# Attention stage: scores of two heads at once for the maxima, stacks by way of DRAM, weighted sums cut at three quarters of the columns

## Chip, cores and metric

One Trainium2 chip, one of its cores. The metric is device time in microseconds (us) of one execution. TensorE is PE, VectorE DVE, ScalarE ACT, GpSimd POOL, SyncE SP; SP issues the DMAs spoken of here. L12 is line 12 of the kernel before.

## The reference

Eight layers are applied to a residual stream of 8 batches x 512 tokens x 128 channels. The layer that changes is a self-attention without a mask, with 16 heads of 8 channels, whose result is added to the stream:

```python
q = (x @ Wq.T).reshape(N, S, H, hd).transpose(0, 2, 1, 3)      # H = 16, hd = 8, S = 512
k = (x @ Wk.T).reshape(N, S, H, hd).transpose(0, 2, 1, 3)
v = (x @ Wv.T).reshape(N, S, H, hd).transpose(0, 2, 1, 3)
energy = jnp.einsum('nhqd,nhkd->nhqk', q, k)
attn = jax.nn.softmax(energy / jnp.sqrt(jnp.float32(hd)), axis=3)
out = jnp.einsum('nhql,nhld->nhqd', attn, v)
```

## The kernel before

Eight stages follow each other: a recurrent layer, a mixture of experts, this attention, another mixture, and four more. The attention stage works in rounds, one per batch, and is a pipeline of three roles: in a round, batch `new` is projected and laid out, batch `now` has the maxima of its scores taken, and batch `former` gets its softmax and its weighted sums. The first round (`new` alone) lies in the stage ahead; then come a round without `former` (from 330 us), seven full rounds of some 57 us, and a last one with `former` alone (from 771 us), beside which the next mixture's front work is done slot by slot (`front.until`). The program order on each engine is written out by hand; engines meet at counted semaphores.

A round has 16 slots. Head dimension 8 would use 8 of PE's 128 rows, and bf16 is too coarse for the scores, so q and k are each split into three bf16 parts (high on ACT, `highs`; middle and low on POOL) and the nine products of parts are stacked on rows 0 to 71 of `qs` and `ks` (9 x 8 dims), with rows 72 to 74 for a shift. The stacks are filled by SP's DMAs, per half (8 heads) 18 of 64 KB from the tile `part` and one of zeros from `nothing` onto the shift rows (`stack`, L1305, L1307). They are double buffered by the batch's parity; the upper halves get their constants once (`heads_fill`).

In slot n of `now`, PE makes the four 128x512 score tiles of head n (`scores`, L1041), each into one of three PSUM banks, and DVE reduces each to 128 row maxima (`maxima`, L1204). After 8 heads the maxima are turned by PE (`turn_maxima`, slots 12 and 2), negated and split into three bf16 parts (ACT L1144, DVE L1211 `rest_of_maxima` after slot 13, POOL L1263 and L1265), and SP copies the parts to the shift rows with three DMAs (`lower`, L1314). In a slot of `former`, PE makes four shifted score tiles, one for each of four heads (`shifted_scores`, L1049, full 128 rows, three PSUM banks), which wait at slots 0 and 8 for `lower`. ACT takes exp of each (L1157), and the weighted sums of the slot before (`weighted_sums`, L1058) follow as 8 matmuls of 512 columns, four heads side by side in strips of 32 columns of PE, in two passes. Every fourth slot a group of four heads is complete: ACT copies the sums (L1175), PE turns them (`turn_sums`, L1072), DVE divides and adds them to the stream (`add_sums`, L1219 to L1222). The order in a full slot is score, shifted, score, shifted, score, shifted, sums of the slot before, score, shifted.

At slot 5 the projections of `new` take two places in the ring of the three score banks (`take_qk`, L1027), and DVE subtracts the high parts from them (`rests`, L1192). SP's order in a round is `lower` of `former`'s half 1, `stack` of half 0, `lower` of `now`'s half 0, `stack` of half 1.

Of the kernel before, what the change touches and what calls it, by code (L numbers as in the profile page):

```python
# [26 lines left out]
P = 128  # L27
# [968 lines left out]
def ring(b, n):  # L996

    item = b[1] * RING + 2 + n
    return item, 2 + item % SCORE_BANKS


def score_place(slot, tile, with_qk):
    n = slot * TILES + tile
    if slot >= TAKE_V:
        n += 1
    return n + 2 if slot >= TAKE_QK and with_qk else n


def heads_fill(act, m, f):


    wide = [HALF_ROWS, f.qs_words.shape[1]]
    act.activation(f.qs_words[P - HALF_ROWS:P, :], m.zeros[P - HALF_ROWS:P, 0:1].to_broadcast(wide), ACT.Copy).then_inc(f.stack_cleared, 1)
    act.activation(f.ks_words[P - HALF_ROWS:P, :], m.pair[P - HALF_ROWS:P, 0:1].to_broadcast(wide), ACT.Copy).then_inc(f.stack_cleared, 1)


def heads_tensor(pe, nc, m, s, f, stage):
# [4 lines left out]
    def take_qk(new, now):  # L1022
        xt_ready(pe, s, new, stage)
        for n, w in ((0, f.wq), (1, f.wk)):
            value, bank = ring(now, QK + n) if now else (n, 2 + n)
            pe.wait_ge(f.ring_read, value + 1)
            pe.matmul(m.bank[bank][:, :], w[:, :], m.xt[:, new[1] % 2, 1:S + 1], start=True, stop=True).then_inc(f.ring_made, 1)  # L1027

    def take_v(now):
        value, bank = ring(now, TAKE_V * TILES)  # L1030
# [4 lines left out]
        last.then_inc(f.ring_made, 1)  # L1035
# [41 lines left out]
    def body(new, now, former):  # L1077
        for slot in range(SLOTS):
# [39 lines left out]
        if former:  # L1118
            weighted_sums(former, SLOTS - 1)
# [8 lines left out]
def heads_scalar(act, nc, m, s, f, stage):  # L1128
    credit(act, f.out_kept, 1)

    def highs(new, now):
        if new[1]:
            for half in range(2):
                act.wait_ge(f.stacked[half], count(new, STACKS, 0))
# [1376 lines left out]
```

## Time and profile before

| | |
|---|---|
| time, median of 3 runs | 2112.41 us (2110.9 to 2114.93) |
| the profiled execution | 2111.25 us, span 2109.3 us |
| attention stage, from its first score matmul to the last round's end | 330 to some 816 us of the span |

The page of the profile gives each engine's busy share of the span; the span runs from the first to the last instruction, and some 2 us of the execution lie outside it. The stages have different limits, so the shares of the whole tell little of this stage; the views below are cut to it. In a timeline a line has the start, the length, the engine, the line of the kernel, the operation with what it writes and reads, a count of neighbours taken together, and in brackets the engine's idle time before it and what ended that.

### The profile page before, as it was taken

How to read it: one execution, taken by the hardware profiler on the slowest of the kernel's cores; microseconds unless marked ns; L12 is line 12 of the kernel's file. 1: busy time of each engine (PE TensorE's matmuls, PEld its weight loads, DVE VectorE, ACT ScalarE, POOL GpSimd, SP SyncE). 2: the span in 40 equal slices, each digit the busy share in tenths (PEclk: the TensorE clock that was granted, in tenths of full speed). 3: DMA queues.
4: the chain of work that ended last, by engine and by line, in shares of the span. 5: the costliest groups of instructions: out<-in, count | busy, mean ns of one | idle time of the engine just before them, and what ended most of it. 6: DMA issues, size and time to landing. Idle time of an engine off the chain costs nothing. (4 is left out here: it accounts for less than half of the span.)

```text
span 2109.3 us, 28392 instructions
## 1 busy us (share of the span) xinstructions
PE 1612.4 (76%) x8402; PEld 946.6 (45%) x8402; DVE 1602.5 (76%) x3270; ACT 1067.1 (51%) x2018; POOL 1079.6 (51%) x907
## 2 busy tenths in 40 slices
PE   5635976999999996975555874897898898883791
PEld 2224971233333333973444872443444344343791
DVE  6986457888888873545886675899999989997564
ACT  4441661566666774645862553544544544530461
POOL 5644771222221113682317775666666666675776
PEclk9665996999999997996876987999899899995896
DMA  9803224333333301223003541000000000000463
GB/s 268 114 0 45 79 87 67 43 44 41 42 45 47 48 2 36 65 78 84 0 1 104 145 130 26 0 1 0 1 1 0 0 0 0 0 1 23 124 166 101
DMA packets 150619, 108.69 MB, mean 52 GB/s; under 512 B 16744, under 2 KB 141936, under 8 KB 150352
## 3 DMA queue, kind: packets, MB, share of 16 engines
q1 hardware_dynamic: 137296, 80.00, 18.7%
q0 software_dynamic: 13184, 27.06, 4.2%
q8 instruction: 60, 0.98, 0.2%
q14 instruction: 79, 0.65, 0.1%
HBM read 42.97 MB, written 44.38 MB: 41 GB/s over the span
## 5 line engine op out<-in xcount | busy, mean ns | idle before, releaser
L1845 POOL TENSOR_TENSOR m_hc<-m_state,bc 128x512 f32<-128x512 f32 x256 | 353.1, 1381 | 206.1 <-DVE m_state L1779 206.1
L1204 DVE TENSOR_REDUCE maxima<-banks 128x1 f32<-128x512 f32 x512 | 320.2, 682 | 33.0 <-PE banks L1041 31.9
L1779 DVE TENSOR_TENSOR_SCAN m_state<-banks,m_drive 128x512 f32<-128x512 f32 x256 | 311.2, 1216 | 25.8 <-ACT banks L1704 23.9
L1157 ACT ACTIVATE h_p<-banks 128x512 f32<-128x512 f32 x512 | 274.4, 597 | 110.2 <-PE banks L1049 108.5
L1704 ACT ACTIVATE banks<-banks,rates 128x512 f32<-128x512 f32 x256 | 168.6, 661 | 304.4 <-PE banks L1541 303.7
L429 ACT ACTIVATE hid<-banks,slot 128x128 f32<-128x128 f32 x708 | 211.4, 367 | 139.2 <-PE banks L348 138.3
L348 PE MATMUL banks<-xt,slot 128*128 128x128 f32 x1416 | 216.8, 290 | 23.2 <-issue 19.1
L1041 PE MATMUL banks<-ks,qs 128*128 128x512 bf16 x512 | 205.4, 404 | 35.3 <-DMA qs<-nothing 22.2
L356 PE MATMUL banks<-slot,hid 128*128 128x128 f32 x1416 | 204.9, 280 | 0.0
L618 DVE TENSOR_TENSOR ys<-banks,slot 128x128 f32<-128x128 f32 x262 | 76.4, 291 | 168.2 <-PE banks L356 162.0
L348 PEld LDWEIGHTS banks<-xt,slot 128*128 128x128 f32 x1416 | 189.3, 202 | 32.0 <-issue 28.3
L1049 PE MATMUL banks<-qs,ks 128*128 128x512 bf16 x512 | 190.5, 381 | 3.1 <-DMA qs<-h_less 1.4
L1532 PE MATMUL banks<-high,choose 128*128 128x512 f32 x256 | 143.3, 560 | 55.9 <-DVE m_drive L1773 31.7
L356 PEld LDWEIGHTS banks<-slot,hid 128*128 128x128 f32 x1416 | 184.4, 197 | 0.0
L1773 DVE TENSOR_TENSOR m_drive<-banks,bc 128x512 f32<-128x512 f32 x256 | 172.4, 673 | 9.3 <-PE banks L1533 8.9
L1263 POOL TENSOR_TENSOR h_less<-less_rest,zeros 8x512 bf16<-8x512 f32 x16 | 16.5, 1030 | 312.4 <-DVE less_rest L1211 312.4
L1540 PE MATMUL banks<-high,choose 128*128 128x512 f32 x256 | 121.5, 475 | 41.6 <-DVE m_state L1779 40.0
L753 POOL DMA_INDIRECT yg<-sorted_y,front2index x128 | 128.0, 1000 | 41.9 <-issue 40.0
L1041 PEld LDWEIGHTS banks<-ks,qs 128*128 128x128 bf16 x512 | 50.0, 98 | 216.6 <-DVE maxima L1204 157.4
L1058 PE MATMUL banks<-h_p,h_v 128*32 128x512 f32 x1024 | 136.4, 605 | 5.7 <-ACT h_p L1157 5.5
L1532 PEld LDWEIGHTS banks<-high,choose 128*128 128x128 f32 x256 | 51.1, 200 | 166.5 <-DVE m_drive L1773 103.4
L760 POOL DMA_INDIRECT home<-ys,home x92 | 109.1, 1186 | 29.5 <-issue 22.1
(626 smaller groups left out, 3120.6 us busy)
## 6 DMA issues: line engine op xcount, KB each, us to landing
xg<-sorted_x SPq DMA_DIRECT2D x38, 256.0 KB
sorted_y<-ys SPq DMA_DIRECT2D x38, 256.0 KB, 2.5
qs<-part SPq DMA_DIRECT2D x144, 64.0 KB
ks<-part SPq DMA_DIRECT2D x144, 64.0 KB
sorted_x<-zeros SPq DMA_DIRECT2D x3, 1984.0 KB, 12.8
xg<-rows SPq DMA_DIRECT2D x20, 258.0 KB
t1w<-in_t1w SPq DMA_DIRECT2D x16, 256.0 KB, 5.5
yg<-home SPq DMA_DIRECT2D x16, 256.0 KB, 3.9
```

What stands on the lines that cost most here:

```text
L348: last = pe.matmul(m.bank[2 + g % 3][:, n * P:(n + 1) * P], f.slot[:, g % SLOT_RING, n * P:(n + 1) * P], x, start=True, stop=True)
L356: last = pe.matmul(m.bank[5 + g % 3][:, 0:P], f.hid[:, g % 3, n, :], f.slot[:, g % SLOT_RING, (NB + n) * P:(NB + n + 1) * P], start=n == 0 ...
L429: act.activation(f.hid[:, g % 3, n, :], m.bank[2 + g % 3][:, n * P:(n + 1) * P], f.func, bias=bias).then_inc(f.hidden, 1)
L1041: pe.matmul(m.bank[bank][:, :], f.qs[:, h, head, tile * P:(tile + 1) * P], f.ks[:, h, head, :], start=True, stop=True).then_inc(f.ring_mad ...
L1049: pe.matmul(m.bank[5 + item % SHIFTED_BANKS][:, :], f.ks[:, h, head, tile * P:(tile + 1) * P], f.qs[:, h, head, :], start=True, stop=True) ...
L1157: act.activation(f.p[:, slot % 2, j, :], m.bank[5 + item % SHIFTED_BANKS][:, :], ACT.Exp, scale=1.0 / math.sqrt(HD)).then_inc(f.exps, 1)
L1204: dve.reduce_max(f.maxima[:, tile, head:head + 1], m.bank[bank][:, :], AX_X).then_inc(f.ring_read, 1)
L1532: pe.matmul(m.bank[4 + n % 2][:, :], chosen, f.high[:, h, 1, half, :], start=True, stop=False)
L1704: act.activation(m.bank[2 + n % 2][:, :], m.bank[2 + n % 2][:, :], ACT.Exp, scale=f.rates[:, col:col + 1]).then_inc(f.decays, 1)
L1773: dve.tensor_tensor(f.drive[:, n % 4, :], m.bank[4 + n % 2][:, :], f.bc[:, b[1] % 2, 0, :], ALU.mult).then_inc(f.driven, 1)
L1779: dve.tensor_tensor_scan(f.state[:, n % 4, :], m.bank[2 + n % 2][:, :], f.drive[:, n % 4, :], 0.0, ALU.mult, ALU.add).then_inc(f.states, 1)
L1845: pool.tensor_tensor(f.hc[:, n % 8, :], f.state[:, n % 4, :], f.bc[:, now[1] % 2, 1, :], ALU.mult).then_inc(f.weighed, 1)
```

## The change

Scores for the maxima: `scores` now makes, in each of two steps of a slot, the tiles of two heads (head k and head k+4 of the half), each from 64 rows only, one head on rows 0 to 63 and one on rows 64 to 127. So eight of the nine products enter the maxima. They go to two neighbouring banks, and DVE takes both with one reduce over 128 x 2 x 512. The ring has two such pairs (banks 2 to 5) instead of three banks, the q and k projections take one pair, and the shifted scores have two banks (6, 7) instead of three. The stacks of the second four heads of a half lie at the other end of the 128 rows.

Order on PE: per slot two shifted tiles, columns 0 to 383 of the weighted sums of the slot before, two shifted tiles, the two pairs of scores, columns 384 to 511 of the weighted sums.

Stacks: four DMAs of 256 KB per batch put the parts into a DRAM tensor (`stage_parts`), and 12 DMAs of 96 KB per half take 24 rows of 4 KB each from there; the source counts 3 copies of 8 rows. The tile `nothing` goes. `lower` has six DMAs of 4 KB instead of three of 8 KB. `heads_fill` has eight fills of 64x2048 words instead of two of 64x8192, of which the first batch waits for four. `add_sums` of the third group moves ahead of slot 15's maxima. Outside the attention stage one semaphore of the first stage is merged with another.

```diff
-PAIRS = [(i, j) for i in range(3) for j in range(3)]
-ONES = len(PAIRS) * HD
+QUARTER = HALF_HEADS // 2
+TRIPLE = 3 * HD
+STACK_ROWS = (0, P - 3 * TRIPLE)
+MAIN_ROWS = (0, HALF_ROWS)
+SHIFT_ROWS = (3 * TRIPLE, P - 3 * TRIPLE - 3)
+COPIES = 4
+FIRST_COPY = (1, 0)
 SLOTS = 16
-RING = 3 + SLOTS * TILES
-SCORE_BANKS = 3
-SHIFTED_BANKS = 3
+PER_SLOT = TILES // 2
+RING = 2 + SLOTS * PER_SLOT
+SCORE_PAIRS = 2
+SHIFTED_BANKS = 2
+SUMS_CUT = 3 * P
 TAKE_V = 2
 TAKE_QK = 5
-QK = TAKE_QK * TILES + 1
-STACKS = 16 * (2 * len(PAIRS) + 1)
+QK = TAKE_QK * PER_SLOT + 1
+STACKS = 16 * 2 * 2 * 3
+STAGED = 16 * COPIES
+LOWERS = 16 * 6
+FILLS = 4
...
-    item = b[1] * RING + 2 + n
-    return item, 2 + item % SCORE_BANKS
-def score_place(slot, tile, with_qk):
-    n = slot * TILES + tile
+    item = b[1] * RING + 1 + n
+    return item, 2 + 2 * (item % SCORE_PAIRS)
...
+def score_heads(slot, n):
+    half, k = slot // HALF_HEADS, slot % HALF_HEADS // 2
+    return half * HALF_HEADS + k, slot % 2 * PER_SLOT + n
...
-    def scores(now, head, tile, with_qk):
-        value, bank = ring(now, score_place(head, tile, with_qk))
+    def scores(now, slot, n, with_qk):
+        value, bank = ring(now, score_place(slot, n, with_qk))
+        head, tile = score_heads(slot, n)
         h = now[1] % 2
         pe.wait_ge(f.ring_read, value + 1)
-        pe.matmul(m.bank[bank][:, :], f.qs[:, h, head, tile * P:(tile + 1) * P], f.ks[:, h, head, :],
-                  start=True, stop=True).then_inc(f.ring_made, 1)
+        for odd in range(2):
+            rows_of, at = slice(MAIN_ROWS[odd], MAIN_ROWS[odd] + HALF_ROWS), head + odd * QUARTER
+            pe.matmul(m.bank[bank + odd][:, :], f.qs[rows_of, h, at, tile * P:(tile + 1) * P], f.ks[rows_of, h, at, :],
+                      start=True, stop=True).then_inc(f.ring_made, 1)
...
-        pe.matmul(m.bank[5 + item % SHIFTED_BANKS][:, :], f.ks[:, h, head, tile * P:(tile + 1) * P], f.qs[:, h, head, :],
+        pe.matmul(m.bank[6 + item % SHIFTED_BANKS][:, :], f.ks[:, h, head, tile * P:(tile + 1) * P], f.qs[:, h, head, :],
                   start=True, stop=True).then_inc(f.scored, 1)
-    def weighted_sums(b, slot):
+    def weighted_sums(b, slot, part):
         group, tile, h = slot // 4, slot % 4, b[1] % 2
-        if tile == 0:
-            pe.wait_ge(f.out_kept, count(b, 4, group + 1))
-        pe.wait_ge(f.exps, (b[1] * SLOTS + slot + 1) * 4)
+        columns = slice(0, SUMS_CUT) if part == 0 else slice(SUMS_CUT, S)
+        if part == 0:
+            if tile == 0:
+                pe.wait_ge(f.out_kept, count(b, 4, group + 1))
+            pe.wait_ge(f.exps, (b[1] * SLOTS + slot + 1) * 4)
         for j in range(4):
-            last = pe.matmul(m.bank[1][32 * j:32 * j + 32, :], f.v[:, h, tile, 4 * group + j, :], f.p[:, slot % 2, j, :],
-                             start=tile == 0, stop=tile == 3)
-        last.then_inc(f.summed, 1)
+            last = pe.matmul(m.bank[1][32 * j:32 * j + 32, columns], f.v[:, h, tile, 4 * group + j, :], f.p[:, slot % 2, j, columns],
+                             start=tile == 0 and part == 0, stop=tile == 3 and part == 1)
+        if part == 1:
+            last.then_inc(f.summed, 1)
...
-            for tile in range(TILES):
-                if now:
-                    scores(now, slot, tile, bool(new))
-                if former and tile == 0 and slot % HALF_HEADS == 0:
-                    pe.wait_ge(f.lowered[slot // HALF_HEADS], count(former, 48, 48))
-                if former:
-                    shifted_scores(former, slot, tile)
-                if former and slot and tile == 2:
-                    weighted_sums(former, slot - 1)
+            if former:
+                if slot % HALF_HEADS == 0:
+                    pe.wait_ge(f.lowered[slot // HALF_HEADS], count(former, LOWERS, LOWERS))
+                shifted_scores(former, slot, 0)
+                shifted_scores(former, slot, 1)
+                if slot:
+                    weighted_sums(former, slot - 1, 0)
+                shifted_scores(former, slot, 2)
+                shifted_scores(former, slot, 3)
+            if now:
+                for n in range(PER_SLOT):
+                    scores(now, slot, n, bool(new))
+            if former and slot:
+                weighted_sums(former, slot - 1, 1)
...
-    def maxima(now, head, with_qk):
-        for tile in range(TILES):
-            value, bank = ring(now, score_place(head, tile, with_qk))
-            dve.wait_ge(f.ring_made, value + 1)
-            dve.reduce_max(f.maxima[:, tile, head:head + 1], m.bank[bank][:, :], AX_X).then_inc(f.ring_read, 1)
-        if head % HALF_HEADS == HALF_HEADS - 1:
-            dve.wait_ge(f.ring_read, value + 1 + SCORE_BANKS)
+    def maxima(now, slot, with_qk):
+        for n in range(PER_SLOT):
+            value, bank = ring(now, score_place(slot, n, with_qk))
+            head, tile = score_heads(slot, n)
+            dve.wait_ge(f.ring_made, 2 * (value + 1))
+            dve.reduce_max(f.maxima[:, tile, head:head + QUARTER + 1:QUARTER], m.banks[:, bank:bank + 2, :], AX_X).then_inc(f.ring_read, 1)
+        if slot % HALF_HEADS == HALF_HEADS - 1:
+            dve.wait_ge(f.ring_read, value + 1 + SCORE_PAIRS)
...
+            if former and slot == 15:
+                add_sums(former, 2)
...
-            if former and slot in (7, 11, 15):
+            if former and slot in (7, 11):
...
+    def stage_parts(b):
+        high, other = count(b, 2, 2), count(b, 1, 1)
+        if b[1] >= 2:
+            for half in range(2):
+                sp.wait_ge(f.stacked[half], count(b, STACKS, -STACKS))
         for part, (made, value) in enumerate(((f.highs, high), (f.middles, other), (f.parted, other))):
             sp.wait_ge(made, value)
-            for pair, parts in enumerate(PAIRS):
-                for n, stacked in ((0, f.qs), (1, f.ks)):
-                    if parts[n] == part:
-                        if b[1] == 0 and (pair + 1) * HD > HALF_ROWS:
-                            sp.wait_ge(f.stack_cleared, 3)
-                        sp.dma_start(stacked[pair * HD:(pair + 1) * HD, h, heads, :],
-                                     f.part[rows_of, n, part, :]).then_inc(f.stacked[half], 16)
-        sp.dma_start(f.qs[ONES:ONES + 3, h, heads, :], f.nothing[0:3, :].unsqueeze(1).to_broadcast([3, HALF_HEADS, S])).then_inc(f.stacked[half], 16)
+            for copy in (part + 1, 0) if part == 2 else (part + 1,):
+                scratch, at = staging(b, 0, copy)
+                sp.dma_start(bass.AP(tensor=scratch, offset=at, ap=[[S, P], [COPIES * P * S, 2], [1, S]]),
+                             f.part[:, :, part, :]).then_inc(f.staged, 16)
+    def stack(b, half):
+        h = b[1] % 2
+        sp.wait_ge(f.scored, count(b, 4 * SLOTS, 2 * SLOTS * (half + 1)))
+        sp.wait_ge(f.staged, count(b, STAGED, STAGED))
+        if b[1] < 2:
+            sp.wait_ge(f.stack_cleared, FILLS * (b[1] + 1))
+        for odd in range(2):
+            heads, first = slice(half * HALF_HEADS + odd * QUARTER, half * HALF_HEADS + (odd + 1) * QUARTER), FIRST_COPY[odd]
+            for third in range(3):
+                row = STACK_ROWS[odd] + third * TRIPLE
+                within = (half * HALF_HEADS * HD + odd * QUARTER) * S
+                scratch, at = staging(b, 0, first + third)
+                sp.dma_start(f.qs[row:row + TRIPLE, h, heads, :],
+                             bass.AP(tensor=scratch, offset=at + within, ap=[[0, 3], [HALF_HEADS * S, HD], [1, QUARTER * S]])).then_inc(f.stacked[half], 16)
+                scratch, at = staging(b, 1, first)
+                sp.dma_start(f.ks[row:row + TRIPLE, h, heads, :],
+                             bass.AP(tensor=scratch, offset=at + within, ap=[[P * S, 3], [HALF_HEADS * S, HD], [1, QUARTER * S]])).then_inc(f.stacked[half], 16)
     def lower(b, half):
         h, heads = b[1] % 2, slice(half * HALF_HEADS, (half + 1) * HALF_HEADS)
         sp.wait_ge(f.less_parted, count(b, 2, half + 1))
         for part in range(3):
-            sp.dma_start(f.qs[ONES + part:ONES + part + 1, h, heads, :], f.less[:, part, :]).then_inc(f.lowered[half], 16)
+            for odd in range(2):
+                row, of = SHIFT_ROWS[odd] + part, slice(odd * QUARTER, (odd + 1) * QUARTER)
+                sp.dma_start(f.qs[row:row + 1, h, heads.start + of.start:heads.start + of.stop, :], f.less[of, part, :]).then_inc(f.lowered[half], 16)
...
+            stage_parts(new)
```

## Rows read from the trace of the kernel before

**Rows 1.** The page: busy time of each engine, share of the span, instructions.

```profile
PE 1612.4 (76%) x8402; PEld 946.6 (45%) x8402; DVE 1602.5 (76%) x3270; ACT 1067.1 (51%) x2018; POOL 1079.6 (51%) x907
```

**Rows 2.** Windows: busy us of PE, PEld, DVE, ACT, POOL; clock; DMA share; GB/s.

```profile
497.00:554.00 57.00, 53.29 (x299) 17.62 (x298) 47.53 (x91) 38.80 (x74) 11.62 (x10) 1.00 0.35 44
608.00:614.00 6.00, 6.00 (x37) 2.13 (x36) 5.36 (x10) 4.03 (x8) 0.00 (x0) 1.00 0.57 69
20.00:30.00 10.00, 9.31 (x23) 4.12 (x22) 7.43 (x14) 4.64 (x7) 5.93 (x6) 1.00 1.15 348
```

**Rows 3.** Groups by line, 556 to 612 us: busy us, mean ns, idle before.

```profile
L1204 DVE TENSOR_REDUCE maxima<-banks 128x1 f32<-128x512 f32 x64 | 40.1, 682 | 3.8 <-PE banks L1041 3.6
L1157 ACT ACTIVATE h_p<-banks 128x512 f32<-128x512 f32 x63 | 33.9, 596 | 14.7 <-PE banks L1049 14.7
...
L1222 DVE TENSOR_TENSOR x<-h_mean,x 128x128 f32<-128x128 f32 x4 | 1.2, 292 | 0.1
```

**Rows 4.** Timeline of PE, 566 to 606 us: slots and the round's end.

```profile
568.14 0.39 PE L1041 MATMUL banks<-ks,qs 128*128 128x512 bf16 x1 [0.21 <-DVE rest L1192]
...
592.82 0.38 PE L1041 MATMUL banks<-ks,qs 128*128 128x512 bf16 x1
...
593.90 0.38 PE L1049 MATMUL banks<-qs,ks 128*128 128x512 bf16 x1
594.21 1.07 PE L1058 MATMUL banks<-h_p,h_v 128*32 128x512 f32 x8
595.20 0.39 PE L1041 MATMUL banks<-ks,qs 128*128 128x512 bf16 x1
...
597.03 1.06 PE L1058 MATMUL banks<-h_p,h_v 128*32 128x512 f32 x8
...
598.91 0.38 PE L1041 MATMUL banks<-ks,qs 128*128 128x512 bf16 x1
...
602.59 1.07 PE L1058 MATMUL banks<-h_p,h_v 128*32 128x512 f32 x8 [0.69 <-ACT h_p L1157]
...
604.93 0.38 PE L1041 MATMUL banks<-ks,qs 128*128 128x512 bf16 x1
```

**Rows 5.** Timeline of PE, 1346 to 1354 us: matmuls of 8 rows.

```profile
1348.11 0.40 PE L1541 MATMUL banks<-low,choose 128*128 128x512 f32 x1
1348.44 1.12 PE L1593 MATMUL banks<-dt,w_delta 8*128 8x512 f32 x2
```

**Rows 6.** Timelines of the engines, 370 to 600 us: the way to the shift rows.

```profile
596.24 0.67 DVE L1211 SCALAR_TENSOR_TENSOR less_rest<-banks,h_less 8x512 f32<-8x512 f32 x1
...
599.27 2.08 SPq L1314 DMA_DIRECT2D qs<-h_less  x3
...
373.69 2.07 SPq L1314 DMA_DIRECT2D qs<-h_less  x3
...
377.07 0.61 PE L1049 MATMUL banks<-qs,ks 128*128 128x512 bf16 x1 [1.42 <-DMA qs<-h_less]
```

**Rows 7.** Timelines of SP and PE, 309 to 332 us: the first stack.

```profile
313.75 0.81 SPq L1305 DMA_DIRECT2D qs<-part  x1
...
330.09 2.05 PE L1041 MATMUL banks<-ks,qs 128*128 128x512 bf16 x4 [22.17 <-DMA qs<-nothing]
```

**Rows 8.** The page's DMA issues: KB each, us to landing.

```profile
sorted_y<-ys SPq DMA_DIRECT2D x38, 256.0 KB, 2.5
```

**Rows 9.** Timeline of SP, 556 to 592 us: a later stack's first transfer.

```profile
577.18 0.65 SPq L1305 DMA_DIRECT2D qs<-part  x1
```

**Rows 10.** Timelines of PE, POOL and DVE, 798 to 832 us: the last round.

```profile
801.35 1.06 PE L1058 MATMUL banks<-h_p,h_v 128*32 128x512 f32 x8
...
803.76 0.64 PE L1058 MATMUL banks<-h_p,h_v 128*32 128x512 f32 x4
...
807.15 1.06 POOL L734 DMA_INDIRECT rows<-front1xn,front1index  x1 [20.50 <-DVE front1index L567]
...
830.87 1.37 DVE L485 TENSOR_SCALAR 3_1xn<-x,3_1mean,3_1rstd 128x128 f32<-128x128 f32 x5 [5.90 <-POOL 3_1rstd L720]
```

More of the change, by code:

```diff
@@ L983, with score_place @@
 HALF_HEADS = NHEADS // 2
-PAIRS = [(i, j) for i in range(3) for j in range(3)]
-ONES = len(PAIRS) * HD
-SLOTS = 16
-RING = 3 + SLOTS * TILES
-SCORE_BANKS = 3
-SHIFTED_BANKS = 3
+QUARTER = HALF_HEADS // 2
[5 more added lines that the diff above has]
+FIRST_COPY = (1, 0)
+SLOTS = 16
+PER_SLOT = TILES // 2
[3 more added lines that the diff above has]
+SUMS_CUT = 3 * P
 TAKE_V = 2
 TAKE_QK = 5
-QK = TAKE_QK * TILES + 1
-STACKS = 16 * (2 * len(PAIRS) + 1)
+QK = TAKE_QK * PER_SLOT + 1
[3 more added lines that the diff above has]
+FILLS = 4
 def ring(b, n):
-    item = b[1] * RING + 2 + n
-    return item, 2 + item % SCORE_BANKS
-def score_place(slot, tile, with_qk):
-    n = slot * TILES + tile
+    item = b[1] * RING + 1 + n
+    return item, 2 + 2 * (item % SCORE_PAIRS)
+def score_place(slot, n, with_qk):
+    n += slot * PER_SLOT
     if slot >= TAKE_V:
         n += 1
-    return n + 2 if slot >= TAKE_QK and with_qk else n
+    return n + 1 if slot >= TAKE_QK and with_qk else n
+def score_heads(slot, n):
+    half, k = slot // HALF_HEADS, slot % HALF_HEADS // 2
+    return half * HALF_HEADS + k, slot % 2 * PER_SLOT + n
 def heads_fill(act, m, f):
-    wide = [HALF_ROWS, f.qs_words.shape[1]]
-    act.activation(f.qs_words[P - HALF_ROWS:P, :], m.zeros[P - HALF_ROWS:P, 0:1].to_broadcast(wide), ACT.Copy).then_inc(f.stack_cleared, 1)
-    act.activation(f.ks_words[P - HALF_ROWS:P, :], m.pair[P - HALF_ROWS:P, 0:1].to_broadcast(wide), ACT.Copy).then_inc(f.stack_cleared, 1)
+    upper, lower = slice(HALF_ROWS, P), slice(0, HALF_ROWS)
+    for h in range(2):
+        for words, value in ((f.qs_words, m.zeros), (f.ks_words, m.pair)):
+            for odd, part in enumerate((upper, lower)):
+                act.activation(words[part, h, :, odd, :], value[part, 0:1].unsqueeze(2).to_broadcast([HALF_ROWS, 2, QUARTER * S // 2]),
+                               ACT.Copy).then_inc(f.stack_cleared, 1)
 def heads_tensor(pe, nc, m, s, f, stage):
@@ L1023, in take_qk @@
         xt_ready(pe, s, new, stage)
+        value, bank = ring(now, QK) if now else (0, 2)
+        pe.wait_ge(f.ring_read, value + 1)
         for n, w in ((0, f.wq), (1, f.wk)):
-            value, bank = ring(now, QK + n) if now else (n, 2 + n)
-            pe.wait_ge(f.ring_read, value + 1)
-            pe.matmul(m.bank[bank][:, :], w[:, :], m.xt[:, new[1] % 2, 1:S + 1], start=True, stop=True).then_inc(f.ring_made, 1)
+            pe.matmul(m.bank[bank + n][:, :], w[:, :], m.xt[:, new[1] % 2, 1:S + 1], start=True, stop=True).then_inc(f.ring_made, 1)
     def take_v(now):
-        value, bank = ring(now, TAKE_V * TILES)
+        value, bank = ring(now, TAKE_V * PER_SLOT)
         xt = m.xt[:, now[1] % 2, 1:S + 1]
@@ L1132, in highs @@
         if new[1]:
-            for half in range(2):
-                act.wait_ge(f.stacked[half], count(new, STACKS, 0))
+            act.wait_ge(f.staged, count(new, STAGED, 0))
+        value, bank = ring(now, QK) if now else (0, 2)
         for n in range(2):
-            value, bank = ring(now, QK + n) if now else (n, 2 + n)
-            act.wait_ge(f.ring_made, value + 1)
-            act.activation(f.part[:, n, 0, :], m.bank[bank][:, :], ACT.Copy).then_inc(f.highs, 1)
+            act.wait_ge(f.ring_made, 2 * value + n + 1)
+            act.activation(f.part[:, n, 0, :], m.bank[bank + n][:, :], ACT.Copy).then_inc(f.highs, 1)
     def minus_maxima(b, half):
@@ L1274, in body @@
         if new:
[L1275 to L1276 removed]
+            value = ring(now, QK + 1)[0] if now else 1
+            pool.wait_ge(f.ring_read, value + SCORE_PAIRS)
             pool.tensor_tensor(f.part[:, :, 1, :], f.rest[:, :, :], m.zeros[:, 0:1].unsqueeze(2).to_broadcast([P, 2, S]), ALU.add).then_inc(f.middles, 1)
@@ L1290, in heads_sync, with staging @@
 def heads_sync(sp, nc, m, s, f, stage):
-    def stack(b, half):
-        h, heads = b[1] % 2, slice(half * HALF_HEADS, (half + 1) * HALF_HEADS)
-        free, high, other = count(b, 4 * SLOTS, 2 * SLOTS * (half + 1)), count(b, 2, 2), count(b, 1, 1)
-        sp.wait_ge(f.scored, free)
-        rows_of = slice(half * HALF_HEADS * HD, (half + 1) * HALF_HEADS * HD)
+    def staging(b, n, copy):
+        return f.parts, ((b[1] % 2 * 2 + n) * COPIES + copy) * P * S
+    def stage_parts(b):
[3 more added lines that the diff above has]
+                sp.wait_ge(f.stacked[half], count(b, STACKS, -STACKS))
@@ L1931, in rwkv_memory @@
         sem("rwkv_" + n) for n in "less less_pool exps below logs inverses steps".split())
-    f.maxima, f.tops, f.sums, f.scaled, f.decay_exp, f.mixes, f.prepared = (
-        sem("rwkv_" + n) for n in "maxima tops sums scaled decay_exp mixes prepared".split())
+    f.maxima, f.tops, f.sums, f.scaled, f.decay_exp, f.mixes = (
+        sem("rwkv_" + n) for n in "maxima tops sums scaled decay_exp mixes".split())
     f.terms, f.ahead_steps, f.k_kept, f.vr_kept = (sem("rwkv_" + n) for n in "terms ahead_steps k_kept vr_kept".split())
```

42 lines of the change are left out of this document (21 added, 21 removed).

## Prediction

> **What bounds the kernel now.** The page's busy line [rows 1] names no bound: PE and DVE are both at 76% of a span of unlike stages. So I cut windows to the attention stage, first one round (first of [rows 2]): of 57.00 us PE is busy 53.29, DVE 47.53, ACT 38.80, the granted clock is 1.00 and the DMAs are busy 0.35 of the time. PE sets the round. The groups by line [rows 3] say the same: the 64 reduces waited 3.6 us in all for PE and the exps 14.7. Then PE's timeline [rows 4]: from sums to sums, 594.21 to 597.03, a plain slot takes 2.82 us, and five matmuls of 512 columns, 592.82 to 593.90, lie 0.216 apart. From the last of them to the strips of 32 columns it is 0.31, so about 0.10 for the change of shape; the two passes of strips and the way back are 0.99, that is 0.86 for four rounds of columns of 0.216 and some 0.10 again. (594.21's eight matmuls are two passes of f32 over four strips that run together, each taken here as 0.43.) What ends the round is a tail: the last slot's sums at 602.59 waited 0.69 for its exps, and the next round begins at 604.93, 2.34 later.
>
> **The change part by part.**
>
> *A plain slot.* Four shifted tiles at 0.216 are 0.86, the sums 0.86, and two pairs 0.43 if the two row halves run beside each other as the four strips do: 2.15. Between them the shape now changes five times instead of twice. The strips' change costs 0.10; the change to 64 rows is in no row, and the nearest is one to 8 rows [rows 5], 0.33 from 1348.11 to 1348.44 where 0.216 would be plain. With 0.10 for all five it is 2.65. Two banks for the shifted tiles instead of three make the fourth wait for the second exp, some 0.05 to 0.09, so 2.74: 0.08 less than before. Below: 2.54, if the two changes to 64 rows and back are free; above: 2.84, if each costs 0.15. I take 2.74, as the one row with few rows shows 0.10. DVE is no bound: a slot's 40.1 / 16 = 2.5 us of reduces [rows 3] reads the same columns in half as many instructions, so it does not grow; nor is ACT with four exps of 596 ns. For slots 0 to 14 this saves 15 x 0.08 = 1.2 us.
>
> The page TensorEngine Tiling (Array Packing) of the Trainium skill, section Tiling Modes, says that a change of tiling mode drains TensorE, while tiles of one mode run independently. The trace agrees with the drain for the strips: 0.31 instead of 0.216. By that rule the five changes are paid each slot, as taken above.
>
> *The tail.* Before, slot 15 begins at 598.91, its sums at 602.59. Now the four shifted tiles come early in the slot, its fourth exp is done some 2.8 after the slot's start, the sums start at 2.85 and the round ends at 2.85 + 2.34 = 5.19 instead of 6.02: 0.8 saved. Two halves of the sums cost one more change, 0.10, inside the bounds (0.4 to 0.8).
>
> *The projections' slot.* Before, q and k held two of three banks and the scores waited twice for `rests` (0.21 at 568.14, and 0.17 once more) [rows 4]. Now one pair is held and one stays for the scores. I take 0.5 saved, with 0 and 1.0 as ends.
>
> *The way to the shift rows.* This is where the change loses. Before, slot 13 begins at 592.82, `less_rest` at 596.24, SP's first copy at 599.27 (3.03 later, with two POOL operations between), and three copies take 2.08 to issue [rows 6]. At the start of the second round PE waited for exactly this, and began 377.07 - (373.69 + 2.07) = 1.31 after the last issue ended. In a steady round the rows are there at 599.27 + 2.08 + 1.3 = 602.65, before the 604.93 at which PE comes: 2.3 us to spare. Now, in slot 13, the pairs come after the shifted tiles, at 1.9; the first pair is ready at 2.3 and two reduces of at most 1.2 (two old ones of 0.60: 40.1 us hold 64 that overlap a little) end at 4.7. Add 3.0 to SP's first copy, six copies at 0.69 = 4.15, and 1.3 to land: 13.2 after the slot's start. PE is through slots 13 and 14 (2.74 each, the turned sums 0.44 in slot 14: without them 598.91 would come at 597.03 + 0.99 + 0.45) and slot 15 with its tail (5.19) at 11.1. Since the shifted tiles are now first in slot 0, the whole of PE stands: about 2.1 us a round. Bounds: 0 if six small copies issue in the time of three, 2.7 if the slot is 2.54 and PE comes earlier. The copies are at the same 0.65 to 0.69 whether 8 or 64 KB [rows 6, 9], so I take 2.1. Behind that wait on PE stand the scores of `now`, hence DVE; nothing hides it.
>
> A round: -1.2 - 0.8 - 0.5 + 2.1 = -0.4 us. Seven starts: -3 us. The round without `former` is paced by DVE; its 32 wide reduces save up to 2.6 and its six copies lose 2.1: I take -0.5.
>
> *The first stack.* Before, SP is free at 313.75 and the first scores run at 330.09 [rows 7], 16.3 us for 19 DMAs and 1.18 MB. Now four staging DMAs come first, 0.82 each: the last is issued from 316.2 and lands about 2.5 later, as a 256 KB store does [rows 8], at 318.7. Then 1.18 MB come back from DRAM. Below: twelve issues of 0.65 and 1.3 to land, 9.1, which would be 327.8 (-2.3). Above: the mean 44 GB/s of a round (first of [rows 2]), 27 us, which gives 345.6 (+15.5). The stacks' own rate while they run is 69 GB/s (second of [rows 2]): 17.1 + 1.3 = 18.4, so 337.1, +7. I take that. The eight fills cover the same words as the two did, and the first stack waits for half of them, so no longer than before. In later rounds the staging stands in SP's order ahead of half 0's stack, which cannot begin before 577.2 [rows 9] as it waits for the former batch's scores; the projections are through PE by 568.14 [rows 4], nine us before, so four issues of 0.8 are hidden. From 577.2 twelve issues of 0.65 end at 585, long before SP has to issue `lower` at 600, and 18 us of transfer end at 595, before 604.9. If that cover went, each us late would stop PE for one, at the same place as the shift rows.
>
> The page DMA: Bandwidth & Descriptors of the Trainium skill, section Why a DMA increments its semaphore by 16 and not by 1, says that a DMA issued by hardware queue uses as many engines, up to 16, as divide the slowest dimension of both its sides. The new source counts 3 and the target 24, which would be three engines. By the fastest row, 348 GB/s with all 16 busy (third of [rows 2]), three make an estimated 65 GB/s and the half stack 18.1 us: +7 as well. What a slower pace would do is rival C.
>
> *The last round.* A slot there took 2.41 (801.35 to 803.76) [rows 10]: exp 0.60 after shifted tile, three banks. With two banks and more changes I estimate 2.6. Twelve such slots come before the scatter at 807.15, which waits for the front's index, and DVE later waits for POOL (5.90 at 830.87), so the delay is handed on: 12 x 0.2 = +2.5, between 0 and 5.
>
> *Moved at no cost.* `add_sums` of the third group, three operations of under 0.3 us (third of [rows 3]), goes ahead of slot 15's two reduces. It delays these by 0.9, to some 10.6 after slot 13's start; PE starts the next round at 13.2, so nobody waits. The merged semaphore and ACT's earlier release of `part` (it waits for the staging instead of both stacks) move nothing that waits now.
>
> *Sum.* 7 - 0.5 - 3 + 2.5 = +6 on the profiled execution's 2111.25 (span 2109.3 and 1.95 around it). That execution is 1.2 below the median of the runs, 2112.4, so on the median the sum is 2118.5, and the times below are on that scale.
>
> **The rivals.**
>
> *A. The rounds do not stop at the shift rows.* If the six copies land within 11.1 us of slot 13's start, each round loses 2.1 less, 7 x 2.1 = 14.7: 2103.8, faster than before. It needs copies that issue at half the price, or maxima 2 us earlier. For it: before, the same way had 2.3 us to spare, and SP, POOL and DVE do nothing else on it that the rows show as a wait. Against it: the copies double, and the pairs come later in their slot. It decides where the way is 2.1 us shorter than I make it.
>
> *B. The row halves do not run beside each other.* Then a slot has 0.43 more: 15 x 0.43 = 6.5 a round, of which PE's later arrival at the shift rows gives back 0.9; 7 x 5.6 = 39, so 2158. For it: no row shows two row halves together. Against it: four column strips do run together, and different banks take the results.
>
> *C. The transfers from DRAM are slower than 69 GB/s.* The start pays every us. Rounds pay too once half a stack takes over 604.9 - 577.2 = 27.7 us, that is below 43 GB/s. At 40 GB/s, 29.5 us and 1.3: the start has +12.4 more, and each round has some 2 behind the 2.1 that it already waits, part of it shared, so up to 7: 2131 to 2138. For it: few rows per transfer with a repeated source. Against it: 4 KB pieces where the old ones had 1 KB.
>
> **How the numbers follow.** The forecast, 0.55, has its own range 2110 to 2128: the start from 0 to 11, a round from -1.1 to +0.8, the last round 0 to 5, not all at one end. Free changes to 64 rows (slot 2.54: 15 x 0.2 = 3.0 saved, 0.6 given back at the shift rows) would make a round -2.8 and the time about 2102; as the nearest row speaks against it, only 0.04 of the forecast's chance lies there. A has 0.25, with 2096 to 2112, B 0.08, C 0.12. No change is within 0.2%, 4.2 us, which is about what a measurement can tell: 2108.2 to 2116.6. The forecast gives 0.04 faster, 0.15 same, 0.36 slower; A gives 0.20 and 0.05; B and C are slower. Together 0.24, 0.20 and 0.56. The range leaves out B and some of A and C: 2100 to 2137.
>
> **What would show it.** PE's timeline of a round: sums part one to the next slot's at 2.74; a wait for the shift rows of about 2 us ahead of the first shifted tile of every round; first scores near 337; six copies issued over some 4.15 us from SP. The spacing of the pairs' matmuls tells B, DMA share and rate between 319 and 337 tell C, no wait at the round's start tells A. The prediction is wrong if a plain slot is below 2.5 or above 2.9, if PE does not wait at the round's start, or if the stack's return takes under 12 or over 25 us.

## The result, and the profile after

The changed kernel takes 2138.38 us (median of 4, 2137.12 to 2140.62) beside 2113.07 of the kernel before: 25.3 us more, a ratio of 1.0116 with the interval 1.0101 to 1.0131. Slower was forecast; the size was not, and the time lies 1.4 us above the range.

Instructions that both kernels have can be laid side by side by their starts, and the difference read along the span. It is -1.9 us in the stage ahead (295 to 301 us), +5.9 at its first scores (330.09 and 335.99), +11.3 at the first full round's projection of v (382.94 and 394.23, weight load included), +18.8 at the last full round's (724.20 and 743.00), and +26.7 once the last round is over (+26.5 at its last turned sums, +26.7 from 850 us on); the later stages give back 0.7. So the losses are 7.8 us at the start, 5.4 by the first full round, 7.5 in six rounds (58.1 instead of 56.88 each), and 7.9 from there to the last round's end.

The windows of the changed kernel, with the columns of [rows 2]: a round, the first stack's transfer, and 3 us after a round's start.

```profile
497.00:554.00 57.00, 51.26 (x406) 16.10 (x411) 43.81 (x58) 38.82 (x72) 10.82 (x10) 0.97 0.17 62
318.00:336.00 18.00, 0.01 (x2) 0.04 (x3) 3.64 (x2) 4.37 (x3) 3.30 (x4) 0.50 0.17 68
562.70:565.70 3.00, 2.95 (x8) 0.47 (x8) 1.17 (x2) 1.82 (x4) 0.00 (x0) 0.50 0.18 72
```

PE is busy 51.26 of 57 us, less than before (53.29), and the clock is 0.97: somewhere in the round PE stands, and somewhere it runs slow. The third window shows where: right behind the round's start it has 0.50, that is 1.2 GHz instead of 2.4. Its timeline over a round's end and start (to be held against [rows 4]), from slot 13 on, with the SP line of the copies to the shift rows (against [rows 6]):

```profile
606.92 0.60 PE L1070 MATMUL banks<-qs,ks 128*128 128x512 bf16 x2
...
614.80 3.74 SPq L1364 DMA_DIRECT2D qs<-h_less  x6
...
618.02 0.63 PE L1096 MATMUL banks<-ident,h_o 128*128 128x128 f32 x4 [0.81 <-ACT h_o L1204]
619.75 0.59 PE L1070 MATMUL banks<-qs,ks 128*128 128x512 bf16 x2 [1.10 <-issue]
620.87 1.09 PE L1070 MATMUL banks<-qs,ks 128*128 128x512 bf16 x2 [0.53 <-ACT h_p L1186]
621.90 1.04 PE L1062 MATMUL banks<-ks,qs 64*128 64x512 bf16 x4
622.87 1.03 PE L1070 MATMUL banks<-qs,ks 128*128 128x512 bf16 x2
```

The turned sums are through at 618.02 + 0.46 = 618.5 (0.46 is what they take where nothing waits behind them, in the next section's first rows), and the first shifted tiles start at 619.75: a stop of 1.26 us. The profile puts 1.10 of it down to "issue", that is to no releaser it knows; SP's sixth copy was issued until 618.54 and 1.21 later PE goes on, as it did after the wait for the copies in [rows 6] (1.31). Then the second two shifted tiles wait for the exps, and the four matmuls of 621.90 take 0.97 to the next line, where a pair of pairs later in the round takes 0.54. A plain slot of the same kernel:

```profile
585.18 0.61 PE L1070 MATMUL banks<-qs,ks 128*128 128x512 bf16 x2
585.72 0.85 PE L1081 MATMUL banks<-h_p,h_v 128*32 128x384 f32 x8
586.50 0.70 PE L1070 MATMUL banks<-qs,ks 128*128 128x512 bf16 x2
587.13 0.61 PE L1062 MATMUL banks<-ks,qs 64*128 64x512 bf16 x4
587.67 0.42 PE L1081 MATMUL banks<-h_p,h_v 128*32 128x128 f32 x8
588.02 0.66 PE L1096 MATMUL banks<-ident,h_o 128*128 128x128 f32 x4
```

It takes 2.84 us, 585.18 to 588.02, as much as before (2.82). The four score matmuls of 587.13 are done in 0.54, 0.43 of columns and 0.11 for the change of shape; one after another their columns would take 0.86, so the row halves run together. The start (against [rows 7]) and the first full round:

```profile
317.91 0.85 SPq L1351 DMA_DIRECT2D qs<-head_parts  x1
...
335.99 1.04 PE L1062 MATMUL banks<-ks,qs 64*128 64x512 bf16 x4 [29.65 <-DMA ks<-head_parts]
...
385.35 0.63 PE L1070 MATMUL banks<-qs,ks 128*128 128x512 bf16 x1 [4.83 <-DMA qs<-h_less]
...
385.64 1.28 ACT L1186 ACT_TABLE_LOAD   x1 [10.97 <-remote]
...
387.58 1.10 PE L1070 MATMUL banks<-qs,ks 128*128 128x512 bf16 x2 [1.60 <-ACT h_p L1186]
```

In the first full round PE stands 4.83 us for the copies (1.42 before, [rows 6]), and then 1.60 for ScalarE, which loads its table for exp only now. Before, the same load lay under PE's alternating scores:

```profile
377.76 1.28 ACT L1157 ACT_TABLE_LOAD   x1 [9.34 <-PE banks L1049]
```

The exps of the last round, ScalarE's timeline:

```profile
814.11 1.08 ACT L1186 ACTIVATE h_p<-banks 128x512 f32<-128x512 f32 x2 [0.49 <-PE banks L1070]
815.37 1.09 ACT L1186 ACTIVATE h_p<-banks 128x512 f32<-128x512 f32 x2 [0.17 <-PE banks L1070]
```

They come in twos with gaps between, waiting for PE. In the last round before the change seven ran in a line:

```profile
796.28 3.75 ACT L1157 ACTIVATE h_p<-banks 128x512 f32<-128x512 f32 x7
```

### The profile page after: what moved, and what is told of

Read it like the earlier page. It is cut to its first block and busy times, and to the rows that moved or that the text cites. A ratio compares the mean times of both kernels' runs of the same rounds, so it can differ in the third digit from the quotient of the medians.

```text
span 2135.3 us, 30090 instructions
## 1 busy us (share of the span) xinstructions
PE 1606.6 (75%) x9364; PEld 949.3 (44%) x9426; DVE 1583.5 (74%) x3014; ACT 1075.0 (50%) x2024; POOL 1080.1 (51%) x906
## 5 line engine op out<-in xcount | busy, mean ns | idle before, releaser
L1235 DVE TENSOR_REDUCE maxima<-banks 128x2 f32<-128x1024 f32 x256 | 300.3, 1218 | 89.1 <-PE banks L1062 88.3
L1070 PE MATMUL banks<-qs,ks 128*128 128x512 bf16 x450 | 158.1, 403 | 31.0 <-ACT h_p L1186 13.8
L1081 PE MATMUL banks<-h_p,h_v 128*32 128x384 f32 (+1 forms) x2048 | 164.0, 396 | 2.1 <-ACT h_o L1204 1.4
L1062 PE MATMUL banks<-ks,qs 64*128 64x512 bf16 x512 | 90.7, 420 | 47.1 <-DMA ks<-head_parts 29.6
L1070 PEld LDWEIGHTS banks<-qs,ks 128*128 128x128 bf16 x512 | 44.7, 98 | 154.9 <-ACT h_p L1186 133.7
## 6 DMA issues: line engine op xcount, KB each, us to landing
sorted_x<-zeros SPq DMA_DIRECT2D x3, 1984.0 KB, 12.8
```

The lines of the kernel that those rows point to most:

```text
L1070: pe.matmul(m.bank[6 + item % SHIFTED_BANKS][:, :], f.ks[:, h, head, tile * P:(tile + 1) * P], f.qs[:, h, head, :], start=True, stop=True) ...
L1081: last = pe.matmul(m.bank[1][32 * j:32 * j + 32, columns], f.v[:, h, tile, 4 * group + j, :], f.p[:, slot % 2, j, columns], start=tile == ...
L1235: dve.reduce_max(f.maxima[:, tile, head:head + QUARTER + 1:QUARTER], m.banks[:, bank:bank + 2, :], AX_X).then_inc(f.ring_read, 1)
```

## The experiments

Their times are given against the kernel before on the same chip; the changed kernel stands at +25.3. A stage between 1100 and 1300 us of the span, which none of them edits, is 3 to 4 us longer in some of these profiles, so a place is read where it lies, not from the span.

### Copies issued part by part

```diff
-        sp.wait_ge(f.less_parted, count(b, 2, half + 1))
-        for part in range(3):
+        for part, made in enumerate((f.less_highs, f.less_middles, f.less_parted)):
+            sp.wait_ge(made, count(b, 2, half + 1))
```

> The changed kernel, with SP issuing the copies to the shift rows part by part as each part is made (high part after ScalarE, middle after POOL's first operation, low after its second) instead of all six after the last part. The rows then land about 2.5 us earlier. Theory S (the stop of TensorE at each round's start, 1.26 us, and the half clock behind it, about 1.4 us, come from the late shift rows): the stop goes, the slow stretch behind it goes, the first full round starts some 2.5 us earlier: 8 x 2.6 + 2.5, about 2115 instead of 2138. Theory X (the exps of slot 0 pace the round's start, the rows are a bystander): under 4 us gained, 2134 or more, and a wait for ScalarE in the place of the one for the rows. Theory C (only the stop itself counts; the low clock has another cause): 8 x 1.26 + 2.5, about 2126.

2120.18 us, +7.1, ratio 1.0029 (1.0016 to 1.0042): 18 us of the 25 are gone. PE at a round's start in this kernel:

```profile
553.56 0.63 PE L1096 MATMUL banks<-ident,h_o 128*128 128x128 f32 x4 [0.81 <-ACT h_o L1204]
554.02 0.59 PE L1070 MATMUL banks<-qs,ks 128*128 128x512 bf16 x2
555.15 0.88 PE L1070 MATMUL banks<-qs,ks 128*128 128x512 bf16 x2 [0.53 <-ACT h_p L1186]
555.96 0.61 PE L1062 MATMUL banks<-ks,qs 64*128 64x512 bf16 x4
```

No stop, and the scores at 555.96 take 0.54 to the next line: no low clock. A round is 55.77 us, 2.3 less than the changed kernel's and 1.1 less than before the change. Theory X allowed under 4 us and falls, though the wait of 0.53 for the exps stays; C's 2126 is too high. S holds for the rounds in its mechanism, at 2.3 us each where it said 2.6, and its 2115 is 5 too low. The first full round is 2.3 earlier too, but still 3.1 late against before.

### Scores ahead of the wait, and a matmul to fill it

```diff
+            if now and former and slot == 0:
+                for n in range(PER_SLOT):
+                    scores(now, slot, n, bool(new))
             if former:
                 if slot % HALF_HEADS == 0:
                     pe.wait_ge(f.lowered[slot // HALF_HEADS], count(former, LOWERS, LOWERS))
...
-            if now:
+            if now and not (former and slot == 0):
```

> The changed kernel, with slot 0's two pairs of scores ahead of the wait for the shift rows instead of behind the shifted tiles. Theory S: the four matmuls (0.54 us) fill part of the stop and let VectorE begin 3 us earlier, so its wait ahead of the projection of v (0.78) goes: 8 x (0.54 + 0.78), about 2127; if the shorter gap also keeps the clock up, 8 x 2.7, about 2117. Theory X (exps pace the start): 0.54 at most a round, 2134 to 2138. A rival on the other side: the shifted tiles come 0.54 later and the exps with them, so nothing is gained.

2131.35, +18.3: 7 us gained, between what S (2127 or 2117) and X (2134 and more) forecast. The second of these two adds, ahead of the same wait:

```diff
+                if slot == 0 and now and former[1]:
+                    for _ in range(1):
+                        pe.matmul(m.bank[6][:, :], f.wv[:, :], m.xt[:, now[1] % 2, 1:S + 1], start=True, stop=True)
```

> The changed kernel, with one f32 matmul of 512 columns (0.86 us, its result is not used) on TensorE ahead of the wait for the shift rows in each round's start but the first full one's. Theory C1 (TensorE's idle gap lets the granted clock fall to half): no low clock after the start of rounds 3 to 8, each some 1.4 us shorter, about 2129. Theory C2 (the clock falls for another reason, or the gap that is left is enough): the low stretch stays, time as the changed kernel's, 2138 plus or minus 2.

2131.11, +18.1. PE at a round's start, of the kernel with the filling matmul:

```profile
559.36 1.02 PE L1114 MATMUL banks<-xt,h_wv 128*128 128x512 f32 x2
560.57 0.61 PE L1070 MATMUL banks<-qs,ks 128*128 128x512 bf16 x2 [0.19 <-DMA qs<-h_less]
561.71 0.88 PE L1070 MATMUL banks<-qs,ks 128*128 128x512 bf16 x2 [0.53 <-ACT h_p L1189]
562.52 0.61 PE L1062 MATMUL banks<-ks,qs 64*128 64x512 bf16 x4
```

This matmul does no work that counts, and what is left of the wait now has its releaser's name, the copies. Yet a round falls from 58.07 to 57.0: the low clock behind the start is gone (0.54 from the scores at 562.52 to the next line, and a granted clock of 1.00 from 561.7 to 564.7), while the first shifted tiles come 1.21 after the turned sums as before. So C1 holds: PE's own gap brings the clock down, and that is worth 1.05 us a round, nearly as much as the stop. With the scores ahead a round is 56.92. There 0.52 of the wait is left and the clock stays up too, but the wait of 0.78 for VectorE at the projection of v, which S wanted gone, is still there.

### Stack DMAs by dimension, then copy

```diff
-                             bass.AP(tensor=scratch, offset=at + within, ap=[[0, 3], [HALF_HEADS * S, HD], [1, QUARTER * S]])).then_inc(f.stacked[half], 16)
+                             bass.AP(tensor=scratch, offset=at + within, ap=[[HALF_HEADS * S, HD], [0, 3], [1, QUARTER * S]])).then_inc(f.stacked[half], 16)
...
-                             bass.AP(tensor=scratch, offset=at + within, ap=[[P * S, 3], [HALF_HEADS * S, HD], [1, QUARTER * S]])).then_inc(f.stacked[half], 16)
+                             bass.AP(tensor=scratch, offset=at + within, ap=[[HALF_HEADS * S, HD], [P * S, 3], [1, QUARTER * S]])).then_inc(f.stacked[half], 16)
```

> The changed kernel, with the 24 rows of each stack DMA ordered by dimension and then by copy (source counts 8 x 3 instead of 3 x 8); the products that the maxima leave out change with it. Theory E (a source that counts 3 puts the transfer on three engines, and this paces the first stack: 17.7 us from the first issue to the first scores): now eight engines, the transfer is paced by its twelve issues of 0.72, the first scores come near 328 instead of 336, and the time is 2130 to 2131. Theory M (DRAM and descriptor latency pace it): less than 2 us gained, 2136 to 2139.

2133.85, +20.8: 4.5 gained. The window of the transfer:

```profile
317.00:334.00 17.00, 2.06 (x8) 0.37 (x8) 7.36 (x9) 6.17 (x4) 3.30 (x4) 0.50 0.40 125
```

SP's first stack DMA and the first scores in PE's timeline:

```profile
319.06 0.80 SPq L1351 DMA_DIRECT2D qs<-head_parts  x1
...
330.44 1.03 PE L1062 MATMUL banks<-ks,qs 64*128 64x512 bf16 x4 [23.29 <-DMA ks<-head_parts]
```

In the changed kernel 0.17 of 16 engines, that is 2.7, move 68 GB/s; here 0.40, or 6.4, move 125. From the first stack DMA's issue (319.06 here) the first scores come 11.4 us later instead of 18.1. E holds in its mechanism; the scores come at 330.4 and not at 328, the time is 3 above E's 2131, and the rounds are as in the changed kernel. By the rule of the Trainium skill in DMA: Bandwidth & Descriptors, Why a DMA increments its semaphore by 16 and not by 1, the slowest dimensions of 3 and 24 give three engines, and of 8 and 24 eight. The shares, 2.7 and 6.4, lie just below these.

### Both edits

> The changed kernel with both edits: copies to the shift rows issued part by part, and the stack DMAs' rows ordered by dimension and then by copy. Theory S+E (late shift rows and three engines are two separate losses): the gains add, 18 us and 6.7 us (the first scores' move), about 2113 to 2114, the time of the kernel before. A rival (faster stack transfers run into the copies' time on SP's queue or on the shared engines, or the first stack's gain is lost in the round without `former`): 2117 or more.

2113.2, -1.1, ratio 0.9995 (0.9984 to 1.0005): the gains add (26.4, beside 18.2 and 4.5 of the single edits), and the change costs nothing any more. First scores come at 330.1, rounds are 55.76, and the last round still loses 5 us: the difference to the kernel before goes from -4.2 at the turned sums ahead of it to +1.1 at its own last ones. (From 850 us on it is -0.1.)

### More edits at once

> The kernel of both edits with four more: slot 0's scores ahead of the wait, ScalarE's table of exp loaded by a small exp in the round without `former` (1.28 us stood ahead of the first full round's exps), whole sums in the last round, whose slots are 2.6 instead of 2.41, and whole sums in each round's tail. Expected if these places hold what the trace shows: -1.3 for the table and -1 for the scores in the first full round, some -3.5 in the last round, -1 in the tails: about 2107, under the kernel before. A rival (scores ahead of the shifted tiles put the exps 0.5 later in a round that no longer stops): 7 x 0.5 given back, about 2111. No change if the last round is paced by its exps alone: 2110.

2115.77, +1.5, not 2107. The rival was right: a round is 56.32 instead of 55.76, so scores ahead of the shifted tiles cost 0.55 where nothing stops. The whole sums of the tail have no part in that: from slot 15's scores to the turned sums it takes as long as without them (546.20 to 549.01, and 543.71 to 546.52). The first full round gained 1.1, from 51.53 to 50.46, and the last round nothing by whole sums: the difference grows there by 6.0, without them by 5.3. One kernel held too many edits; what each was worth has to be read from its own place.

### Undivided sums

```diff
-SUMS_CUT = 3 * P
+SUMS_CUT = S
...
-            if former and slot:
-                weighted_sums(former, slot - 1, 1)
...
```

> The changed kernel with the copies issued part by part, and the weighted sums undivided: all 512 columns between the second and the third shifted tile. Theory D (the division costs its change of shape and shortens nothing: 0.78 + 0.36 for the two parts against 0.99): a plain slot 2.69 instead of 2.84, 7 x 15 x 0.15 = 16 less than with the copies alone (2120): about 2104. Theory W (the division is what lets the exps keep up: undivided sums put the third and fourth exp 0.2 later, and the next slot's sums wait for them): no gain, 2118 or more, with a wait of the sums for ScalarE.

2112.13, -2.2, with the copies part by part: 8 us less than with these alone, half of what D said. A round is 54.67 instead of 55.77. PE's timeline has both theories in it:

```profile
541.22 1.07 PE L1081 MATMUL banks<-h_p,h_v 128*32 128x512 f32 x8
542.21 0.66 PE L1070 MATMUL banks<-qs,ks 128*128 128x512 bf16 x2
542.81 0.61 PE L1062 MATMUL banks<-ks,qs 64*128 64x512 bf16 x4
543.78 0.39 PE L1070 MATMUL banks<-qs,ks 128*128 128x512 bf16 x1 [0.37 <-ACT h_p L1183]
...
549.86 1.06 PE L1081 MATMUL banks<-h_p,h_v 128*32 128x512 f32 x8 [0.42 <-ACT h_p L1183]
```

The sums take 0.99 where the two parts took 0.78 and 0.35, but now PE waits for exps in some slots. The division loses more than the exps give back.

### Six copies in the kernel before

```diff
...
-            sp.dma_start(f.qs[ONES + part:ONES + part + 1, h, heads, :], f.less[:, part, :]).then_inc(f.lowered[half], 16)
+            for q in range(2):
+                four = slice(4 * q, 4 * q + 4)
+                sp.dma_start(f.qs[ONES + part:ONES + part + 1, h, heads.start + 4 * q:heads.start + 4 * q + 4, :], f.less[four, part, :]).then_inc(f.lowered[half], 16)
```

> The kernel before with six copies of 4 KB to the shift rows instead of three of 8 KB. Theory P (the stop comes from the copies and from the pairs' later place in their slot together; before, 2.3 us were to spare and three more copies take 1.9): no stop in the steady rounds, only the first full round and the last pay some 2 us: 2113 to 2118. Theory Q (six copies alone make each round stop): 7 x 1 and the low clock behind it, 2122 or more.

2118.38, +4.1, ratio 1.0021 (1.0010 to 1.0032). Rows of PE at the first full round and at a steady one:

```profile
382.89 0.61 PE L1049 MATMUL banks<-qs,ks 128*128 128x512 bf16 x1 [3.97 <-DMA qs<-h_less]
...
612.77 0.38 PE L1041 MATMUL banks<-ks,qs 128*128 128x512 bf16 x1
612.99 0.38 PE L1049 MATMUL banks<-qs,ks 128*128 128x512 bf16 x1
```

The first full round waits 3.97 instead of 1.42; the steady ones do not wait at the shift rows at all, since the old order had 2.3 us to spare. P holds there: the steady rounds' stop needs the copies and the new order together, the first full round's needs the copies alone. The time is 0.4 above P's range, as the copies also cost elsewhere: in three of the six steady rounds the stack that SP issues behind them is so late that ScalarE waits at the projections (2.41 at 460.47, put down to the zeros of `nothing`), and the round is 0.6 to 0.9 longer.

### The last round alone

```diff
+        last_round, n = b[1] == BATCHES - 1, slot * 4 + j
+        if last_round:
+            pe.wait_ge(f.exps, item - n + max(0, n + 1 - 3))
...
+        pe.matmul(m.bank[(6, 7, 5)[n % 3] if last_round else 6 + item % SHIFTED_BANKS][:, :],
```

with the whole sums behind the third shifted tile in that round. (The diff is cut to the bank; the exps read it in the same order.)

> The changed kernel, with only its last round altered: a third bank for the shifted tiles there, whole sums behind the third tile. Theory B (two banks make the exps of the last round wait for TensorE in pairs): its exps run back to back again and it is some 4 us shorter, 2134. Theory X (the round is late by its start alone: the stop and the low clock behind it): 2137 to 2139.

2133.38, +20.2, 5 us less than the changed kernel. ScalarE's exps of that round run together again, seven in a line:

```profile
801.05 3.50 ACT L1194 ACTIVATE h_p<-banks 128x512 f32<-128x512 f32 x7
```

From the turned sums ahead of the round to its own last ones the difference to the kernel before grows by 1.8 us, where the changed kernel's grows by 8.2. B holds. Whole sums alone gained nothing in this round, as seen above, so it is the third bank, with the third tile that it lets run ahead of the sums.

### What the runs point to, together

> The changed kernel with what the runs so far point to: copies issued part by part, stack DMAs ordered by dimension then copy, undivided sums, the exp table loaded early, and in the last round a third bank for the shifted tiles (bank 5, which the scores no longer use there) with the sums behind the third tile, as before the change. If the places are independent: first scores as before, first full round about 1 us later, rounds of 54.7 instead of 56.9 (7 x 2.2 = 15 less), last round as before the change: 2099 to 2102. If the last round's 4 us come from something else than its banks: 2103 to 2106. If the faster stack and the undivided sums get in each other's way: 2110 or more.

2099.91, 13.2 under the kernel before, ratio 0.9932 (0.9916 to 0.9948): faster than both. Rounds are 54.7, and the last round is as long as before the change, -10.9 at the turned sums ahead of it and at its own last ones. The clock of a round:

```profile
497.00:554.00 57.00, 52.77 (x312) 14.79 (x310) 45.67 (x60) 40.83 (x77) 11.61 (x10) 1.00 0.20 63
```

## Why the prediction was wrong, step by step

The sum had +6 and 25.3 came. By place the start lost 7.8 (7 said), the round without `former` with the first full round's start 5.4 (-0.9 said), the six rounds 7.5 (-2.4), the last one 7.9 (2.5); the stages around give back 2.6 (26.0 in all between the two profiled spans). None of the three signs of being wrong showed up: slot, wait and transfer all lie inside their bounds, and what was missed lies beside them.

*The first stack* was right: 335.99 against 337.1, a loss of 7.8 against 7. That the rate taken from the old stacks (69 GB/s, at a DMA share of 0.57) is the one that the three engines gave (68, at 0.17) is luck; the estimate from three engines, which the prediction set beside it, had the cause.

*The way to the shift rows* was right as a mechanism and too large: slot 13 begins at 606.92, the copies are issued from 614.80 (7.9 later, 7.7 said) and land by 619.75 (12.8, 13.2 said), six issues in 3.74 instead of 4.15; PE comes after 11.6, not 11.1. So 1.26, not 2.1.

*What that stop brings with it* was left out, and this is the first failed step. "About 2.1 us a round" priced the wait alone. The low clock behind it is 1.05 more, by the filling matmul. VectorE, which gets its scores late, then held PE 0.78 at the projection of v, of which 0.54 stays without the stop (560.19 in the kernel with the copies part by part). Taking the copies' delay away shortens a round by 2.3 in all, 1.8 times the stop.

*The plain slot* was mis-sized: 2.84 instead of 2.74, which cancels the 1.2 us a round that it was to save. The term for the 64 rows was right (0.11 for 0.10), and so were the halves' running together, so rival B fell, and the wait for the exp (0.09: 0.63 from 586.50 to 587.13, and 0.54 at 545.10 of the kernel with undivided sums, where nothing waits). Too small were the changes from the strips back: 0.13 each (0.78 and 0.35 less 0.65 and 0.22), as the 0.99 less 0.86 of before already had it. The five come to 0.59 instead of 0.50. The Trainium skill, TensorEngine Tiling (Array Packing), Tiling Modes, says that a change of tiling mode drains TensorE. The trace agrees at all five.

*The tail* is as forecast (slot 15 with it 5.22, from 613.26 to 618.48), but only half of the 0.8 was kept. What moved out of the tail meets slot 0, where no sums lie between the shifted tiles, and with two banks the third tile waits 0.53 for an exp. The projections' slot gave 1.2 instead of 0.5. Read from sums to sums over a whole round without the stop, the tail with the two slots behind it saves 0.4, the projections' slot 1.2, and all other slots together lose 0.5: such a round is 1.1 shorter than before, not 2.5.

*The round without `former`* was the largest miss for its size: -0.5 and -0.4 were said, and the first full round's projection of v came 5.4 late. Its stop was priced as 2.1, set off against 2.6 from the reduces; only 1.0 of that came (330.1 to 375.7 before, 336.0 to 380.5 now). The wait grew by 3.4, and the load of the exp table, hidden in the trace of before, came out behind it. Of the 5.4 the earlier copies take back 2.3 and the early table with the scores ahead 1.1; the table alone gives 0.7 (50.5 in the last kernel, 51.2 with the same undivided sums and no early table). Most of the rest is the clock once more. In the round without `former` the projections of q and k take 3.71 up to the next scores (350.05 to 353.76, clock 0.55 from 348 to 355) where they took 1.82 before (344.19 to 346.01, clock 1.00 from 337 to 347), and VectorE waits for them. How much of that is the change's doing is not shown: the kernel before with six copies, which edits nothing at that place, has 0.51 there in its profile (343 to 350).

*The last round* was called 0.2 a slot, 2.5 in all, and its banks with the divided sums cost some 5: by so much the difference grows there even where the stop is gone (5.3, with both edits). The stop and the low clock ahead of it, which the sum did not have there at all, make up the rest of the 7.9.

Rival A was the right counter-case. Its condition did not hold, but an edit of two lines brings it about, and 18 us with it, where A said 14.7. Rival C was not seen; the transfers ran at 68 GB/s, and that its 2131 to 2138 nearly meets the measured time is chance.

## What to carry to other kernels

A wait that stops the engine that sets the pace can cost more than its length, here 2.3 for 1.26: look for a low clock behind it and for the next engine's delay, and look at the first and last round, where the cover is thinner, on their own. Before parts are gathered and sent together, see whether the first part could be sent when it is made. Count what an order takes away between two uses of the same buffers: with two banks instead of three, work placed between the uses is what hides the exps, and where a slot has none it shows.

## What was not expected of the hardware

In every steady round of the changed kernel PE stood 1.26 us and soon after 0.53, and then ran some 3 us at half clock (0.50 from 562.7 to 565.7); in the two kernels that put work into the first of these gaps it kept 2.4 GHz through the same place, though the work of one of them was of no use. The 0.53 alone, left in the kernel with the copies part by part, did not bring it down either (1.00 from 555.1 to 558.1). The wait that makes the gap is marked "issue" in the changed kernel's profile, and gets its releaser, the copies, in the first full and the last round and in the runs that shorten it. And transfers that keep 2.7 of 16 engines busy moved as many bytes a second as the old stacks with 9 of them busy ([rows 2]: 0.57 of 16 at 69 GB/s), by pieces of 4 KB from DRAM.
